# Softmax rows scaled on GpSimd before their transposes, in a fused attention and mixture-of-experts kernel

### What is the reference?

```python
# B, T, M = 4, 1024, 512; G, H, D = 4, 4, 128 (four groups of four heads)
q = jnp.einsum('bim,ghmd->bghid', x, w_aq)
k = jnp.einsum('bim,gmd->bgid', x, w_ak)
v = jnp.einsum('bim,gmd->bgid', x, w_av)
q, k = _rope(q), _rope(k)
s = jnp.einsum('bghid,bgjd->bghij', q * qk_mult, k * qk_mult)
s = s - INF_APPROX * mask            # causal: i < j is masked
p = jax.nn.softmax(s, axis=-1)
o = jnp.einsum('bghij,bgjd->bghid', p, v)
r = jnp.einsum('bghid,ghdm->bim', o, w_ao)
...
x = x + _layernorm(attention(_layernorm(x)))
x = x + _layernorm(ffn(_layernorm(x)))   # 32 experts, top 4, and a shared expert
```

### What was edited?

GpSimd multiplies each row block of exponentials in place by its reciprocal sums before the transposes read it. The two reciprocal transposes of a unit and the buffer `onorm` are gone; ScalarE copies the output bank straight into the high half and VectorE subtracts that for the low half. VectorE takes the reciprocals of unit u+1 at the start of unit u, and GpSimd scales them at the start of its unit u.

```diff
--- before.py
+++ after.py
@@ -357,7 +355,7 @@
         @block.gpsimd
         def _(pool):
             pool.sem_inc(stage_free, 2)
-            pool.sem_inc(o_split, 1)
+            pool.sem_inc(scaled, 4)
 
             def split(hi, lo, n, base, used):
 
@@ -423,8 +421,20 @@
                         tab = sin[:, t:t + 1, :].to_broadcast([P, H + 1, HALF])
                         nc.gpsimd.tensor_tensor(dst[:, :, 0, :], src[:, :, 1, :], tab, ALU.mult)
                         nc.gpsimd.tensor_tensor(dst[:, :, 1, :], src[:, :, 0, :], tab, ALU.mult).then_inc(crossed, 1)
+
+                    def scale(u):
+
+                        for a in range(IB):
+                            n = 2 * u + a
+                            wait_apart(pool, rinv_ready, it * 2 * len(UNITS) + n + 1)
+                            p = probs(u, a)[:, 0:(IB * UNITS[u][0] + a + 1) * P]
+                            nc.gpsimd.tensor_scalar(p, p, rinv[:, n % 4:n % 4 + 1], 1.0, ALU.mult, ALU.mult).then_inc(scaled, 1)
+
+                    scale(0)
                     for u, (ib, h) in enumerate(UNITS):
                         pl0 = it * 22 + 1
+                        if u + 1 < len(UNITS):
+                            scale(u + 1)
                         if u == RELOAD and reload:
                             wait_apart(pool, xt_out, it * 64 + 80)
                             for n, part in enumerate((xTh, xTl)):
@@ -446,14 +456,6 @@
                             k = R_STAT[u]
                             wait_apart(pool, str_ready, it * 4 + k * 2 + 1)
                             scale_shift(pl0, pl, 5 + 9 * k, mvr[:, k, 0:1], mvr[:, k, 1:2], scr[:, k], scr_ready)
-                        if h == 0:
-
-                            n = len(PROJECT_LAST) + (IB * (u % 2 + 1) if u >= HALFU else 0)
-                            pool.wait_ge(r_done, it * NT + n + 1)
-                        wait_apart(pool, o_free, it * MG + (OUTPUTS.index(("o", u)) + 1 + 2))
-                        nc.gpsimd.tensor_scalar(slot(oTh, u), onorm[:], 1.0, 1.0, ALU.mult, ALU.mult).then_inc(o_hi, 1)
-                        pool.wait_ge(o_hi, it * len(UNITS) + u + 1)
-                        nc.gpsimd.tensor_tensor(slot(oTl, u), onorm[:], slot(oTh, u).bitcast(F32), ALU.subtract).then_inc(o_split, 1)
 
                         if u in R_ADD:
                             k = R_ADD[u]
@@ -601,6 +603,7 @@
                     def recips(u):
                         for n in (2 * u, 2 * u + 1):
                             v.wait_ge(s_read, it * SG + NT + n + 1 + 2)
+                            v.wait_ge(scaled, it * 2 * len(UNITS) + n + 1)
                             nc.vector.reciprocal(rinv[:, n % 4:n % 4 + 1], rsum[:, n % 4:n % 4 + 1]).then_inc(rinv_ready, 1)
 
                     def lo_pair(n):
@@ -610,11 +613,11 @@
                         nc.vector.tensor_tensor(ptl[:, n % 2, 0:w], TP[:, n % 2, 0:w], pth[:, n % 2, 0:w].bitcast(F32),
                                                 ALU.subtract).then_inc(tp_lo, 1)
 
-                    def norm_out(u):
-
-                        v.wait_ge(over_ready, it * len(UNITS) + u + 1)
-                        nc.vector.tensor_tensor(onorm[:], bank("o", u)[:, 0:IB * P], onorm[:],
-                                                ALU.mult).then_inc(o_free, 1)
+                    def low_out(u):
+
+                        v.wait_ge(o_hi, it * len(UNITS) + u + 1)
+                        nc.vector.tensor_tensor(slot(oTl, u), bank("o", u)[:, 0:IB * P], slot(oTh, u).bitcast(F32),
+                                                ALU.subtract).then_inc(o_free, 1)
 
                     def add_results(tiles, copies=False, it=it):
                         for t in tiles:
@@ -674,14 +677,14 @@
                         add_results(PROJECT_LAST[3:4], copies == "last")
                     for u, (ib, h) in enumerate(UNITS):
                         ahead = u + 2 < len(UNITS)
+                        if u + 1 < len(UNITS):
+                            recips(u + 1)
                         for jp in range(ib + 1):
                             n = PAIR_OF[(u, jp)] + 1
                             if jp == 0 and ib == 0:
                                 add_results(PROJECT_AT.get(u, []), copies == "middle")
                             if n < NPAIR:
                                 lo_pair(n)
-                            if jp == ib and u + 1 < len(UNITS):
-                                recips(u + 1)
                             if jp == 0 and ib > 0:
                                 add_results(PROJECT_AT.get(u, []), copies == "middle")
                             if jp < 2 and ahead:
@@ -689,7 +692,7 @@
                         if ib == 0 and ahead:
                             row_max(u + 2, 1)
                         beside(u)
-                        norm_out(u)
+                        low_out(u)
                     if g == G - 1:
                         add_results(PROJECT_LAST, it=v.snap(it + 1))
 
@@ -838,8 +841,11 @@
                                 exp(u + 2, jp - late)
                         beside(u)
                         act.wait_ge(pv_done, it * NPAIR + PAIR_OF[(u, ib)] + 1 + 2)
-                        act.wait_ge(o_split, it * len(UNITS) + u + 1)
-                        nc.scalar.copy(onorm[:], bank("o", u)[:, IB * P:2 * IB * P]).then_inc(over_ready, 1)
+                        if h == 0:
+
+                            n = len(PROJECT_LAST) + (IB * (u % 2 + 1) if u >= HALFU else 0)
+                            act.wait_ge(r_done, it * NT + n + 1)
+                        nc.scalar.copy(slot(oTh, u), bank("o", u)[:, 0:IB * P]).then_inc(o_hi, 1)
                         if ib == 0 and ahead:
                             exp(u + 2, 1)
                     beside(len(UNITS))
@@ -895,7 +901,7 @@
                 if a == 0:
 
                     last = -1 if late else max(u for u in range(len(UNITS)) if UNITS[u][0] == ib)
-                    pe.wait_ge(o_split, it * len(UNITS) + (last + 1 + 1))
+                    pe.wait_ge(o_free, m0 + (2 if late else OUTPUTS.index(("o", last)) + 1 + 2))
                     pe.wait_ge(stage_free, it * 10 + (2 if late else 12))
                 for h in range(H):
                     place = ib // (NIB // 2), h, slice(a * P, (a + 1) * P)
@@ -979,21 +985,12 @@
                     def transpose_pair(n):
                         u, jp = PAIRS[n]
                         if jp == 0:
-                            pe.wait_ge(s_read, it * SG + NT + 2 * u + 2 + 2)
+                            pe.wait_ge(scaled, it * 2 * len(UNITS) + 2 * u + 2 + 4)
                         pe.wait_ge(tp_lo, tp0 + (2 * NT + n + 1))
                         for m, (jj, a) in enumerate(blocks(u, jp)):
                             j = 2 * jp + jj
                             ins = nc.tensor.transpose(TP[:, n % 2, m * P:(m + 1) * P], probs(u, a)[:, j * P:(j + 1) * P], ident)
                         ins.then_inc(tp_done, 1)
-
-                    def spread(u):
-
-                        pe.wait_ge(rinv_ready, it * 2 * len(UNITS) + 2 * u + 2)
-                        for a in range(IB):
-                            n = 2 * u + a
-                            ins = nc.tensor.transpose(bank("o", u)[:, (IB + a) * P:(IB + a + 1) * P],
-                                                      rinv[:, n % 4:n % 4 + 1].to_broadcast([P, P]), ident)
-                        return ins
 
                     def value_pair(u, jp):
                         n = PAIR_OF[(u, jp)]
@@ -1010,8 +1007,6 @@
                             ins = mm3(bank("o", u)[:, a0 * P:IB * P], vh[:, j], vl[:, j], pth[:, n % 2, cols], ptl[:, n % 2, cols],
                                       jp == 0 and jj == 0, jp == ib and jj == 1)
                             m += IB - a0
-                        if jp == ib:
-                            ins = spread(u)
                         ins.then_inc(pv_done, 1)
 
                     def out_project(t):
```

More of the change, by code:

```diff
@@ L152, in attention @@
         scx, scr, sch, mr = sb("scx", [P, 2, 3]), sb("scr", [P, 2, 3]), sb("sch", [P, 2, 6]), sb("mr", [P, 2, 2])
-        onorm = sb("onorm", [P, IB * P])
         negmax, rsum, rinv = sb("negmax", [P, 4]), sb("rsum", [P, 4]), sb("rinv", [P, 4])
@@ L216, in attention @@
         max_ready, rinv_ready = sem("max_ready"), sem("rinv_ready")
-        over_ready = sem("over_ready")
+        scaled = sem("scaled")
         pv_done = sem("pv_done")
         o_hi = sem("o_hi")
-        o_split = sem("o_split")
         o_free = sem("o_free")
```

### Where does the old version spend its time?

How to read it: one execution, slowest core, us unless ns; L and a number is a source line. 1 busy time by engine, 2 the same in 40 slices (tenths; PEclk the granted TensorE clock), 3 DMA queues, 4 the chain that set the end, 5 groups by cost and what they waited for, 6 DMA issues and landing times. The chain is left out here.

```text
span 3595.0 us, 74355 instructions
## 1 busy us (share of the span) xinstructions
PE 3377.7 (94%) x20374; PEld 2897.4 (81%) x20375; DVE 2172.0 (60%) x4752; ACT 1618.2 (45%) x3639; POOL 1725.4 (48%) x2228
## 2 busy tenths in 40 slices
PE   6999999999999999999999999985898999999987
PEld 5888888888888888888878888874687878788766
DVE  6666665666666566666656666656764454454448
ACT  2544545445454354544535445443122555555544
POOL 2645435444354353644536445354522555555548
PEclk9999999999999999999999999996899999999999
DMA  2211103111021220210312102026333888888877
GB/s 78 75 33 39 60 19 113 58 39 60 19 66 42 78 83 21 64 43 29 111 42 63 44 28 68 22 83 230 109 106 90 185 204 179 195 187 185 188 174 267
DMA packets 232290, 339.46 MB, mean 94 GB/s; under 512 B 20848, under 2 KB 106096, under 8 KB 231184
## 3 DMA queue, kind: packets, MB, share of 16 engines
q1 hardware_dynamic: 198672, 244.43, 21.2%
q0 software_dynamic: 33280, 91.02, 12.8%
HBM read 225.00 MB, written 110.38 MB: 93 GB/s over the span
## 5 line engine op out<-in xcount | busy, mean ns | idle before, releaser
L610 DVE TENSOR_TENSOR ptl<-TP,pth 128x512 fp32r<-128x512 f32 (+1 forms) x640 | 407.5, 637 | 268.1 <-ACT pth L785 257.8
L785 ACT CAST pth<-TP 128x512 fp32r<-128x512 f32 (+1 forms) x640 | 346.9, 549 | 332.8 <-PE TP L986 329.2
L886 PE MATMUL O<-pth,vh 128*128 128x256 f32 (+1 forms) x1280 | 402.1, 314 | 27.2 <-DVE ptl L610 24.1
L598 DVE TENSOR_REDUCE negmax<-S 128x1 f32<-128x384 f32 (+7 forms) x512 | 379.6, 747 | 32.6 <-PE S L971 27.1
L888 PE MATMUL O<-pth,vl 128*128 128x256 f32 (+1 forms) x1280 | 359.1, 281 | 0.0
L887 PE MATMUL O<-ptl,vh 128*128 128x256 f32 (+1 forms) x1280 | 358.8, 280 | 0.0
L886 PE MATMUL S<-wph,shared 128*128 128x512 f32 (+1 forms) x1024 | 353.6, 345 | 1.7 <-DVE shared L551 1.7
L887 PE MATMUL S<-wpl,shared 128*128 128x512 f32 (+1 forms) x1024 | 346.2, 338 | 0.0
L888 PE MATMUL S<-wph,shared 128*128 128x512 f32 (+1 forms) x1024 | 345.0, 337 | 0.0
L777 ACT ACTIVATE prob<-S,negmax 128x768 f32<-128x768 f32 (+5 forms) x288 | 266.1, 924 | 138.9 <-DVE negmax L598 138.9
L424 POOL TENSOR_TENSOR work<-work,cst 128x320 f32<-128x320 f32 x128 | 133.1, 1040 | 407.1 <-ACT work L769 407.1
(11 more groups left out here) (319 smaller groups left out, 9318.0 us busy)
## 6 DMA issues: line engine op xcount, KB each, us to landing
raww<-in_L_ffn_w_dram SPq DMA_DIRECT2D x95, 512.0 KB, 9.3
stage<-in_L_attn_w_aq_dram SPq DMA_DIRECT2D x68, 256.0 KB, 2.8
stage<-in_L_attn_w_ao_dram SPq DMA_DIRECT2D x64, 256.0 KB, 2.6
work<-in_L_attn_x_dram SPq DMA_DIRECT2D x64, 256.0 KB, 2.8
xt_d<-work SPq DMA_DIRECT2D x64, 256.0 KB, 2.9
a<-acc_d SPq DMA_DIRECT2D x64, 256.0 KB, 4.1
shared<-xt_d POOLq DMA_DIRECT2D x6, 2048.0 KB, 11.3
h_d<-work SPq DMA_DIRECT2D x40, 256.0 KB, 3.0
```

The costliest lines, as they stand in the source:

```text
L598: nc.vector.tensor_reduce(negmax[:, n % 4:n % 4 + 1], S[:, a, 0:(IB * ib + a + 1) * P], AX_X, ALU.max, negate=True).then_inc(max_ready, 1)
L610: nc.vector.tensor_tensor(ptl[:, n % 2, 0:w], TP[:, n % 2, 0:w], pth[:, n % 2, 0:w].bitcast(F32), ALU.subtract).then_inc(tp_lo, 1)
L785: nc.scalar.copy(pth[:, n % 2, 0:w], TP[:, n % 2, 0:w]).then_inc(tp_hi, 1)
L886: mm(out, ah, bh, start=first, stop=False)
```

### What were the times without the change?

| | |
|---|---|
| time, median of 3 | 3607.38 us |
| span of the profiled execution | 3595.0 us |
| TensorE (PE) busy | 3377.7 us, 94% |
| VectorE (DVE) busy | 2172.0 us, 60% |
| GpSimd (POOL) busy | 1725.4 us, 48% |
| ScalarE (ACT) busy | 1618.2 us, 45% |

### Faster or slower?

The kernel now needs 21.6% more time.

The changed kernel takes 4384.82 us (4383.78 to 4393.3) against 3605.24 us (3602.18 to 3612.14) before in the same comparison: the ratio is 1.2163, 95% interval 1.2144 to 1.2182. It is slower by 780 us, where 345 us had been forecast.

What follows compares the result with a forecast made beforehand. The prediction took TensorE to bound the attention: 25.5 us of waits less 3.8 us saved, net 21.7 us an iteration, times 16, add 347 us, giving a forecast of 3950 us, range 3810 to 4050.

Steps and rivals of the forecast that it cites:

- TensorE sets the pace in the attention: In the sixteen attention iterations TensorE's instructions follow almost without gap; only work taken off it or waits put in count.
- The saving: Two reciprocal transposes per unit leave TensorE: about 0.24 us a unit, 61 us for 16 units in 16 iterations.
- The chain: First transposes of unit u+1 wait for copy, subtraction, reciprocals and scalings after unit u-1: 3.5 us in units 10, 14.
- units 10, 12 and 14: Second half of an iteration: TensorE was to lose 3.5 us in units 10 and 14, about 8 in unit 12.
- GpSimd's side work ahead of the scaling: GpSimd's in-order side work behind unit 11 stands ahead of the scaling, so unit 12 loses about 8 us.
- The sum of the waits: TensorE's waits per iteration: 25.5 us lost against 3.8 saved, net 21.7, times 16: 347 us.
- units 2, 4 and 6: First half: matmuls cover part, weight splits stand ahead of the scaling; losses of about 4, 4 and 2.5 us.
- Unit 8: The output projection ahead of its transposes was to cover the wait there, so no loss was counted.
- The rival: Reciprocals and scalings run ahead, TensorE never waits, only the saving is left: about 3546 us; faster by over 0.3%: 0.04.

### Why was the prediction right in its direction and wrong in size?

The main cause: the change puts GpSimd's scaling between the exponentials and the transposes, in front of the engine that sets the pace, and TensorE waits 592.8 us for it; during and after these waits its clock is halved at times, and its busy time is 279 us longer. Half of its busy time at the halved clock (669.8 us after, 94.2 us without scaling) makes 288 us, so by this estimate the clock accounts for that. Without the reciprocals and the scaling, and all else as in the change, the kernel took 3551.37 us; with them 4384.82 us. That idle time by itself brings the clock down is not shown by a run: it fits the windows, and all four kernels with the waits.

- That TensorE sets the pace in the attention, and only its work and waits count: right. Its idle time is two thirds of what the scaling costs (551 of 830 us of span) and its slower work the rest, while VectorE, ScalarE and GpSimd all end with lower shares (50, 37 and 41%).
- The saving, 0.24 us for each of 256 units, 61 us: about right; it measured 54.5 us with the scaling left out.
- The chain (copy of unit u-1, low half, reciprocals, two scalings) of 3.5 us in front of the transposes of a long unit: right in kind and size. Inside units 10, 12 and 14 the forecast was 3.5, 8 and 3.5 us and the trace shows 4.15, 8.06 and 3.33. The 0.65 us more inside unit 10 are statistics of side work that VectorE has ahead of the low half: 0.68 us of them start at 969.54 and the low half at 970.43, 0.84 us after the copy ends.
- GpSimd's side work ahead of the scaling: right. Without the weight splits the waits fell by 211 us and the kernel took 4098.17 us.
- The sum of the waits failed as a sized term: 25.5 us an iteration was forecast, 37.6 measured. Inside units 2, 4 and 6 it was 4.90, 6.85 and 4.83 us and not 4, 4 and 2.5. The start of the iteration, 2.8 us, was left out. Unit 8 was called covered by the output projection, and waits 2.69 us, because on GpSimd a normalisation, a multiplication and a weight split stood ahead of its scaling until 948.2. In all, 408 us of waits had been forecast and 592.8 were measured, 185 us more.
- The step that was missing altogether is TensorE's clock. The sum priced all its work as if the clock stayed where it was, but behind the waits the granted clock was 1.2 GHz in stretches (0.50 in the windows) where all twenty windows read of one iteration before had been at 2.4 GHz. The busy time rose by 279 us over the kernel without scaling. Against that, TensorE's net idle time grew by 551 us and not by the full 592.8, as its other waits came to 184 us and not 222. The misses, 185 and 279 us and 6.5 us of saving, less these 42 us, make 428 of the 435 us between 3950 and 4385 us.
- The rival, that the reciprocals and scalings run ahead and TensorE never waits (3546 us), did not come about: GpSimd was idle for 8.29 us before a scaling, waiting for reciprocals that VectorE took behind the low half. Nor did a better place alone bring it: with reciprocals and scalings of odd units moved ahead of the low half and the side work, the kernel still took 3996.0 us. Of that, 216.6 us were waits for scalings of exponentials that were ready only just in time (inside unit 10 they ended 3.4 us before the transposes began, and the two scalings took 2.10 of these), and 88.0 us a new wait that the move made by itself. Whether some other place avoids both was not tried.

### What carries over to other kernels?

Before work is moved from the busiest engine to an idle one, find where its result is next needed in the busiest engine's order: 54.5 us of transposes were saved here, and the 2 us scaling that replaced them sat between a producer that was only just in time and its consumer. For every in-order queue on the new path, list what stands ahead of the new instruction; side work that was all but free while its queue had slack becomes a wait, 211 us here for the weight splits. And price a wait of several us on TensorE at more than its length: in these runs each us of added idle time came with 0.5 to 0.6 us of added busy time, most of it from the lower clock.

### What did the runs show of the hardware?

- The cost of the clock was not expected: after an idle time of 8.06 us four transposes took 1.11 us instead of 0.60, and the windows showed 0.59, 0.50 and 0.88 before the full clock was back. After 4.15 us of idle the first transposes still ran at full rate (0.66 us) and the window from 975 to 980 us was at 0.50; so the loss can lie behind the wait and not at it.
- GpSimd's load is not what lowers TensorE's clock: with the scalings cut to one column GpSimd was busy for 1555.4 us, less than the 1725.4 us before the change, and still the clock was 0.911 against 0.979. TensorE's busy time rose by 211 us for 371 us of idle time, much the same ratio as with the full scalings (279 for 551).
